# A fused attention and mixture-of-experts layer on one core: the tile plan is made by five ages of rows, twelve of sixteen output pieces are finished beside tiles and one is left for the end

**Profiler page.** The page is one execution under the profiler, slowest core; times in us unless marked ns, Lnnn a source line. Parts: engine busy times, 40 slices in busy tenths (PEclk is TensorE's granted clock), DMA queues, the critical chain, the costliest instruction groups (busy, mean ns, idle before and its releaser), DMA issues.

```text
span 797.4 us, 18678 instructions
## 1 busy us (share of the span) xinstructions
PE 760.5 (95%) x5787; PEld 441.6 (55%) x5787; DVE 500.7 (63%) x1502; ACT 464.0 (58%) x881; POOL 280.8 (35%) x444
## 2 busy tenths in 40 slices
PE   6899999999999999999999999999999999999980
PEld 3333333433333433333433333889999999999980
DVE  2676566787765687766677897556653333333766
ACT  2668668558668657667667766343343343343454
POOL 2132132041366131266131276123454222222445
PEclk9999999999999999999999999999999999999995
DMA  6002900000013000013000012966898886678847
GB/s 169 1 2 65 306 2 1 1 1 29 15 41 134 1 2 15 20 42 115 1 1 1 2 54 90 306 204 180 267 269 292 265 241 210 222 210 265 267 152 246
DMA packets 61761, 93.89 MB, mean 118 GB/s; under 512 B 10272, under 2 KB 32640, under 8 KB 61536
## 3 DMA queue, kind: packets, MB, share of 16 engines
q1 hardware_dynamic: 53792, 73.74, 30.5%
q0 software_dynamic: 6480, 17.83, 5.9%
q10 hardware_dynamic: 1392, 1.12, 0.5%
HBM read 69.45 MB, written 23.22 MB: 116 GB/s over the span
## 4 chain that ended last, share of the span: by engine, by line
PE 86%; DVE 6%; POOL 2%; issue 2%; DMA 2%; SPq 1%; ACT 0%; ACTq 0%; POOLq 0%; DVEq 0%
PE scores L734 19%; PE scores L821 16%; PE scores L833 15%; PE acc L755 15%; PE scores L665 4%; PE misc L682 3%; DVE p_sb L1162 2%; PE misc L659 2%; PE scores L808 2%; PE misc L670 2%; PE misc L639 1%; PE misc L689 1%; POOL expert_in_scratch L1431 1%; PE misc L676 1%; PE misc L634 1%
## 5 line engine op out<-in xcount | busy, mean ns | idle before, releaser
L869 ACT ACTIVATE p_sb<-scores 128x1024 f32<-128x1024 f32 (+3 forms) x384 | 293.7, 820 | 132.2 <-PE scores L734 131.2
L1162 DVE TENSOR_SCALAR p_sb<-p_sb 128x1024 f32<-128x1024 f32 (+3 forms) x384 | 225.3, 603 | 92.7 <-ACT p_sb L869 88.7
L1412 POOL TENSOR_SCALAR_AFFINE_SELECT p_sb<-p_sb 128x256 f32<-128x256 f32 x256 | 113.1, 457 | 285.8 <-DVE p_sb L1162 285.5
L734 PE MATMUL scores<-heads 32*128 32x512 f32 (+3 forms) x1536 | 193.1, 536 | 1.6 <-DVE heads L1030 1.6
L755 PE MATMUL acc<-p_sb,v_aug 128*17 128x512 f32 (+3 forms) x1536 | 161.0, 492 | 0.1
L970 ACT ACTIVATE x_t<-scores,b_t 128x128 f32<-128x128 f32 x284 | 81.1, 368 | 103.9 <-PE scores L821 103.3
L833 PE MATMUL scores<-w_sb,x_t 128*128 x568 | 134.3, 380 | 0.0
L1458 POOL DMA_INDIRECT expert_out_scratch<-x_in,dest x71 | 69.5, 979 | 176.0 <-DVE dest L1323 109.0
L734 PEld LDWEIGHTS scores<-heads 32*128 32x128 f32 x1536 | 70.8, 183 | 82.4 <-issue 47.2
L833 PEld LDWEIGHTS scores<-w_sb,x_t 128*128 128x128 f32 x568 | 102.5, 190 | 11.1
L1330 DVE TENSOR_TENSOR x_t<-scores,b_sb 128x256 f32<-128x256 f32 x71 | 30.1, 424 | 124.4 <-PE scores L833 122.1
(11 more groups left out here) (178 smaller groups left out, 711.2 us busy)
## 6 DMA issues: line engine op xcount, KB each, us to landing
w_sb<-in_L_ffn_W_dram SPq DMA_DIRECT2D x32, 512.0 KB, 4.5
heads<-in_L_ffn_W_dram SPq DMA_DIRECT2D x23, 512.0 KB, 4.4
v_aug<-in_L_ffn_W_dram SPq DMA_DIRECT2D x12, 512.0 KB, 4.4
z<-in_L_ffn_W_dram SPq DMA_DIRECT2D x12, 512.0 KB
kr<-expert_in_scratch SPq DMA_DIRECT2D x36, 130.0 KB, 2.2
latent<-expert_in_scratch SPq DMA_DIRECT2D x35, 130.0 KB, 3.1
p_sb<-expert_out_scratch SPq DMA_DIRECT2D x16, 256.0 KB, 3.7
out_dram<-p_sb SPq DMA_DIRECT2D x16, 256.0 KB, 4.1
```

Of the source, the lines that this page charges most:

```text
L734: mm = nc.tensor.matmul(scores[:, SCORES_AT[b, u + j // 2] % S_SLOTS, j % 2, o:CHUNK], heads[rows, g % 2, 1, kt * P:(kt + 1) * P], heads[r ...
L869: nc.scalar.activation(p_sb[:, u % P_SLOTS, :, o:CHUNK], scores[:, SCORES_AT[b, u] % S_SLOTS, :, o:CHUNK], ACT.Exp, scale=SCALE).then_inc( ...
L1162: nc.vector.tensor_scalar(pp, pp, EXP_LO, EXP_HI, ALU.max, ALU.min).then_inc(s_clip, 1)
L1412: nc.gpsimd.affine_select(out=pp, in_=pp, compare_op=ALU.is_ge, fill=0.0, base=0, pattern=[[0, 2], [1, P]], channel_multiplier=-1).then_in ...
```

**Timings so far.**

| what | value |
|---|---|
| median of 3 runs | 798.04 us |
| the profiled execution | 799.14 us |
| its span in the profile | 797.4 us |
| TensorE busy | 760.5 us, 95% |
| VectorE busy | 500.7 us, 63% |
| ScalarE busy | 464.0 us, 58% |
| GpSimd busy | 280.8 us, 35% |
| end of the last matmul, by the chain of waits | 775.47 us |
| last tile's rows: median from issue of the indirect store to landing | 2.5 us |
| load of a half piece from the scratch, median to landing | 3.8 us |
| one 128x2 addition in the plan (DVE), median | 164 ns |
| one 128x480 comparison in the plan (DVE) | 651 ns |

**Computes.**

```python
def attn(x, W_DQ, W_UQ, W_QR, W_DKV, W_UK, W_UV, W_KR, W_O):
    c_q, c_kv = x @ W_DQ, x @ W_DKV
    Q = concat([heads(c_q @ W_UQ), rope(heads(c_q @ W_QR))])     # 16 + 8 per head
    K = concat([heads(c_kv @ W_UK), broadcast(rope(x @ W_KR))])
    V = heads(c_kv @ W_UV)
    scores = where(causal, clip(Q @ K.T, -80.0, 80.0), -inf)
    return (softmax(scores / sqrt(24.0)) @ V) @ W_O
def ffn(x, Wg, W1, b1, W2, b2):
    p, i = top_k(softmax(x @ Wg), 2)
    return sum_over_k(p[k] * (relu(x @ W1[i[k]] + b1[i[k]]) @ W2[i[k]] + b2[i[k]]))
x = layernorm(x + attn(x, ...))
x = layernorm(x + ffn(x, ...))
```

**Change tried.** The plan is made in three parts in place of two. `plan_two`, in units 2 to 17 of the last batch's attention, plans the tiles that are full with rows of the first two batches; `plan_three`, from unit 60 as before, fills up to 41 tiles with rows of the third; `plan_rest`, beside tiles 13 to 25, plans the other 30 tiles by four ages of rows. All rows of the first two batches are then done by tile 49, those of the first three by tile 55, and those of all but the last piece by tile 67. The statistics of twelve pieces are taken beside tiles 54 to 67; pieces 12 to 14 are loaded once 67 tiles are stored, and piece 15 once all are. The number of tiles stays 71. Apart from that, TensorE waits for the unit matrix (`ident`) alone before the first transposes, and for the down weights (`wdown`) before the first product with them. In the diff, the removed body of `plan_stage` (it stands above), `plan_three` (the stages of before over `full2` as a start) and the middle stages of `plan_rest` (running sums, comparisons, look-ups of the same kind) are left out.

```diff
@@ -54,17 +54,19 @@
 SECOND = ((B - 1) * S * TOPK - E * (P - 1) + P - 1) // P
 THIRD = SECOND + ((B - 1) * S * TOPK - SECOND * P + E * (P - 1)) // P
 R_SLOTS, Y_SLOTS, W1_SLOTS, W1_AHEAD = 6, 4, 12, 8
-TAIL_TILES = 24
+TAIL_TILES = 28
 TAILS_AT = 20
 PIECE, PIECES = 2, TOKENS // (2 * P)
 OLD_PIECES, RING = 3 * (TOKENS // (2 * P)) // 4, 8
-EARLY = 8
-LOADS_AT = [THIRD + 7 + 3 * i // 4 for i in range(OLD_PIECES)]
-STATS_AT = {THIRD + 5 + i + (i > 3): i for i in range(EARLY)}
+FIRST_TWO = SECOND + E
+LAST_PIECE = ((TOKENS - 2 * P) * TOPK + E * (P - 1)) // P
+EARLY = OLD_PIECES
+STATS_AT = {FIRST_TWO + 5 + i + i // 4: i for i in range(EARLY)}
+LOADS_AT = [at + 2 for at in STATS_AT]
 RSTDS_AT = {at + 1: i for at, i in STATS_AT.items() if at + 1 < MOE_TILES}
 SHIFTS_AT = {at + 3: i for at, i in STATS_AT.items() if at + 3 < MOE_TILES}
 OUT_AT = {at + 4: i for at, i in STATS_AT.items() if at + 4 < MOE_TILES}
-LAST_BEHIND = 6
+OUT_FIRST = 8
 ROW = D + 4
 DUMMY = 4 * P
 ROWS_OUT = DUMMY + TOKENS
...
+FIRST_PLAN_AT, FIRST_STAGES, LAST_STAGES = 2, 6, 13
...
-TAIL += [step for k in range(PLAN_STAGES) for step in (("tile", 13 + k), ("plan", k))]
-TAIL += [("tile", n) for n in range(13 + PLAN_STAGES, TAIL_TILES)]
+TAIL += [step for k in range(LAST_STAGES) for step in (("tile", 13 + k), ("plan", k))]
+TAIL += [("tile", n) for n in range(13 + LAST_STAGES, TAIL_TILES)]
...
-        s_first = sem("first_constants_loaded")
+        s_ident, s_first = sem("identity_loaded"), sem("down_weights_loaded")
...
                         row = sp.value_load(tail_row[0:1, e:e + 1], min_val=0, max_val=SPARE - P)
                         sp.dma_start(xs_d[bass.ds(row, P), :], zero_rows).then_inc(tails_zero, 16)
                     if n == LOADS_AT[0]:
+                        all_stored(FIRST_TWO)
+                    if n == LOADS_AT[OLD_PIECES * 2 // 3]:
                         all_stored(THIRD)
                     for i in range(OLD_PIECES):
                         if n == LOADS_AT[i]:
                             piece_in(i)
-                for i in range(LAST_BEHIND):
+                for i in range(OUT_FIRST):
+                    piece_out(i)
+                all_stored(LAST_PIECE)
+                for i in range(OLD_PIECES, PIECES - 1):
+                    piece_in(i)
+                for i in range(OUT_FIRST, OLD_PIECES - 1):
                     piece_out(i)
                 all_stored(MOE_TILES)
-                for i in range(OLD_PIECES, PIECES):
-                    piece_in(i)
-                for i in range(LAST_BEHIND, PIECES):
+                piece_in(PIECES - 1)
+                for i in range(OLD_PIECES - 1, PIECES):
                     piece_out(i)
...
-                pe.wait_ge(s_first, 16 * 3)
+                pe.wait_ge(s_ident, 16)
                 for kind, n in PROLOGUE:
+                    if (kind, n) == ("c_t", 0):
+                        pe.wait_ge(s_first, 16 * 2)
                     if (kind, n) == ("kr", 0):
                         pe.wait_ge(s_setup, 3)
...
-                act.dma_start(ident[:], c_ident).then_inc(s_first, 16)
+                act.dma_start(ident[:], c_ident).then_inc(s_ident, 16)
                 act.dma_start(wdown[:, :, 0:LAT], w_dq.rearrange("(t p) n -> p t n", p=P)).then_inc(s_first, 16)
                 act.dma_start(wdown[:, :, LAT:P], w_dkv.rearrange("(t p) n -> p t n", p=P)).then_inc(s_first, 16)
...
                         if b == B - 1 and PLAN_AT <= u < PLAN_AT + PLAN_STAGES * PLAN_EVERY and (u - PLAN_AT) % PLAN_EVERY == 0:
-                            plan_stage((u - PLAN_AT) // PLAN_EVERY, False)
+                            plan_three((u - PLAN_AT) // PLAN_EVERY)
+                        if (b == B - 1 and FIRST_PLAN_AT <= u < FIRST_PLAN_AT + FIRST_STAGES * PLAN_EVERY
+                                and (u - FIRST_PLAN_AT) % PLAN_EVERY == 0):
+                            plan_two((u - FIRST_PLAN_AT) // PLAN_EVERY)
                         clip(b, u)
...
+                    plan_step(nc.vector.tensor_reduce(to, some, AX.X, ALU.add))
+
+                def picked(n, first, values, which):
+
+                    kinds = values.shape[-1]
+                    some = plan[:, 0:n * kinds].rearrange("p (a b) -> p a b", a=n)
+                    plan_step(nc.vector.tensor_tensor(some, iota[:, first:first + kinds].unsqueeze(1).to_broadcast([P, n, kinds]),
+                                                      which.unsqueeze(2).to_broadcast([P, n, kinds]), ALU.is_equal))
+                    plan_step(nc.vector.tensor_tensor(some, some, values.unsqueeze(1).to_broadcast([P, n, kinds]),
+                                                      ALU.mult))
+
+                def gathered(n, kinds, to):
+
+                    some = plan[:, 0:n * kinds].rearrange("p (a b) -> p a b", a=n)
+                    plan_step(nc.vector.tensor_reduce(to, some, AX.X, ALU.add))
+
+                def summed(end, lists, experts):
+
+                    v = end.rearrange("p (l e) -> p l e", l=lists)
+                    for e in experts:
+                        plan_step(nc.vector.tensor_tensor(v[:, :, e:e + 1], v[:, :, e:e + 1], v[:, :, e - 1:e], ALU.add))
+
+                a_, b_ = slice(0, E), slice(E, 2 * E)
+
+                def plan_two(stage):
+
+                    n, counts = SECOND, load[:, 0, :]
+                    te, rr, r128 = tile_expert[:, 0:n], tile_u[:, 0:n], t128[:, 0:n]
                     if stage == 0:
+                        plan_step(nc.vector.tensor_scalar(thr, iota[:, 0:NTHR], float(P), None, ALU.mult))
+                        regions(range(2))
+                        compare(counts, ALU.is_gt)
+                        plan_step(nc.vector.tensor_reduce(ceil2, over, AX.X, ALU.add))
                     elif stage == 1:
+                        compare(counts, ALU.is_ge)
+                        plan_step(nc.vector.tensor_reduce(full2, over, AX.X, ALU.add))
+                        plan_step(nc.vector.tensor_scalar(full2, full2, -1.0, None, ALU.add))
+                        plan_step(nc.vector.tensor_copy(ends[:, a_], full2))
+                    elif stage == 2:
+                        summed(ends[:, a_], 1, range(1, 5))
+                    elif stage == 3:
+                        summed(ends[:, a_], 1, range(5, E))
+                        plan_step(nc.vector.tensor_tensor(starts[:, a_], ends[:, a_], full2, ALU.subtract))
+                        shifts(row_shift[:, a_], starts[:, a_])
+                    elif stage == 4:
+                        reached(n, ends[:, a_], te)
+                        picked(n, 0, row_shift[:, a_], te)
+                    elif stage == 5:
+                        gathered(n, E, rr)
+                        plan_step(nc.vector.tensor_scalar(r128, iota[:, 0:n], float(P), None, ALU.mult))
+                        plan_step(nc.vector.tensor_tensor(rr, rr, r128, ALU.add))
+                        plan_step(nc.vector.tensor_scalar(r128, te, float(E), -float(E + 1), ALU.is_ge, ALU.mult))
+                        plan_step(nc.vector.tensor_tensor(te, te, r128, ALU.add))
+
...
+                def plan_rest(stage):
+
+                    n, kinds = NT - SECOND, 4 * E
+                    te, ru, rr, r128 = tile_expert[:, SECOND:NT], tile_u[:, 0:n], tile_r[:, 0:n], t128[:, 0:n]
+                    if stage == 0:
+                        regions(range(4))
+                        nc.vector.tensor_tensor(tail_row[:], load[:, 0, :], row_shift[:, a_], ALU.add).then_inc(tails_ready, 1)
+                        plan_step(nc.vector.tensor_tensor(bounds[:, a_], bounds[:, a_], full2, ALU.add))
+                        plan_step(nc.vector.tensor_tensor(ceil2, ceil2, bounds[:, a_], ALU.max))
+                    elif stage in (1, 2):
+                        compare(load[:, TILES - 2 if stage == 1 else 0, :], ALU.is_gt)
+                        plan_step(nc.vector.tensor_reduce(bounds[:, (2 + stage) * E:(3 + stage) * E], over, AX.X, ALU.add))
+                    elif stage == 3:
+                        plan_step(nc.vector.tensor_tensor(n_tiles, bounds[:, E:5 * E], bounds[:, 0:4 * E], ALU.subtract))
+                        plan_step(nc.vector.tensor_copy(ends, n_tiles))
+                        summed(ends, 4, range(1, 4))
+                    elif stage == 4:
+                        summed(ends, 4, range(4, E))
+                    elif stage == 5:
+                        for l in range(1, 4):
+                            plan_step(nc.vector.tensor_tensor(ends[:, l * E:(l + 1) * E], ends[:, l * E:(l + 1) * E],
+                                                              ends[:, l * E - 1:l * E].to_broadcast([P, E]), ALU.add))
...
+                    elif stage == 12:
                         plan_step(nc.vector.tensor_scalar(te, te, float(E - 1), None, ALU.min))
...
@@ -1387,16 +1493,18 @@
                     elif kind == "send":
                         send_off(B - 1, n)
                     elif kind == "plan":
```

(118 more changed lines are left out.)

**After the run.** The edit hardly moved the run time (-0.38%).

The changed kernel takes 794.49 us (median of 6 executions, 793.23 to 797.51), the kernel before 798.12 us (median of 6). The ratio is 0.9962, with a 95% interval of 0.9947 to 0.9976: faster by 0.4%. The prediction was 792.2 us.

What follows compares the result with a forecast made beforehand. The prediction took TensorE to bound the kernel until the last matmul at 775.47 us, then VectorE. Its terms, -6 (pieces) - 1 (start) + 1.2 (first plan), made about -6 us: 792.2 us, range 789.5 to 795.5.

Steps and rivals of the forecast that it cites:

- The pieces, 6 us: After the last matmul: seven of eight output pieces leave their place on VectorE, ending the kernel at about 791.3 us, 6 us won.
- the new limit: At the kernel's end: latency of the last store (landing near 780.5 us) and piece 15's load (784.3 us), no longer VectorE.
- The early start: At the kernel's start: transposes can begin 1.4 us earlier, of which later loads leave about 1 us won.
- The first part of the plan, 1.2 us: In 22 us where VectorE is already busy: added chained steps put 1.2 us on the path.
- the 33 steps and 7 us that were assumed: In the first plan: some 33 chained steps of 0.16 to 0.5 us each, about 7 us of VectorE.
- the buffers ahead of TensorE: During the first plan: these buffers take up most of its about 7 us of VectorE, leaving 1.2 us on the path.
- The longer plan beside tiles and the twelve pieces: Beside tiles, VectorE is busy for less than half the time, so the longer plan has room; no cost in the sum.
- The way to a slower kernel that was named: VectorE late for last-batch masks and clips, finer pieces holding up tiles: 9 us lost against 7 won, 800 us; slower 0.05.

**Why the prediction was right in its direction, and where its sum failed.**

The main cause of the gain is the order of the output pieces. With the plan in three parts and TensorE's first wait put back as it was, the kernel took 795.00 us with the new order of pieces and 801.03 us with the old one; by the ratios to the kernel before (0.9960 and 1.0034) that is 5.9 us. Before the change, VectorE went through eight pieces one after another when the last tile was done, at 1.9 to 2.3 us each; after it, three and, once a last load has landed, one. The predicted time was 792.2 us (range 789.5 to 795.5), the measured one 794.49 us: inside the range, faster as forecast, but with 3.6 us won where about 6 were summed. The terms, one by one:

- **The pieces, 6 us: right.** Traces say 5.6 us (21.9 to 16.4 us behind the last matmul), the runs 5.9. Also the new limit was named rightly: the last store and the load of the last piece. The load was put 8.8 us behind the last matmul and landed 788.46 - 779.43 = 9.0 us behind it. That this is so close is in part luck. The result weighed at 776.3 us, a microsecond to the store's issue and 2.5 us to its landing add up to 779.8 us, not to the 780.5 us that the prediction wrote; and in the changed kernel's trace the last store took 3.40 us to land, not 2.5. In the trace of the changed kernel with the first part of the plan moved to the batch before, the last indirect store took 2.40 us and the load behind it 3.37 us, one after the other. The Trainium skill, "DMA: Bandwidth & Descriptors", section "Anatomy of one DMA", puts about 2 us of fixed cost on a DMA of the GpSimd path, whatever its size, and most of it on the confirmation that the data has landed. The indirect store is of this path and carries 128 KB; its 2.40 us agree, the 3.40 us are more. By that page of the Trainium skill, a smaller last store would save little, which is an estimate; no run here tried one.
- **The early start (the first transposes begin before the down weights are in), 1 us: this step failed.** The first matmul did come 2.2 us earlier (4.41 against 6.60 us), more than the 1.4 us that the prediction took: it put the first rows at the median of four loads, near 5.2 us, and the first of the four landed by 4.3 us. With the clock kept, all later matmuls were 2.3 us ahead for 450 us. What was left out is the clock. In two of the four traces with the early start the granted clock fell to half (1.2 GHz), at 21.4 and at 24.1 us, for 6.8 and 13.6 us while TensorE was fully busy. That took back 2.6 us in one trace and 5.9 us in the other (from 0.9 to 6.7 us behind the kernel before); the second had already lost its start, from 2.4 us ahead, to longer waits for the first rows and to slower matmuls before 14 us. The early start alone on the kernel before took 800.33 us against 797.43. In none of four pairs of kernels did the start bring a gain that shows. The ratios to the kernel before, with it and without, are 0.9962 and 0.9960 in the changed kernel (794.49 and 795.00 us), 0.9957 and 0.9950 with the first plan moved, 1.0068 and 1.0034 with the old order of pieces, and 1.0042 and 1 with nothing else changed. Counting executions more than 3 us above the fastest of their kernel: 13 of 36 with the early start (four kernels), 4 of 94 without it (four kernels). The Trainium skill, "TensorE: Matmul & The Clock Gate", section "Part 1: The HAM clock gate", says that the same kernel comes to full clock at different moments in different runs, as its activity monitor does not start with the kernel. Two traces agree: in two kernels that are alike up to there, both with their first matmul at 5.65 us and no wait behind it, the first four products with the down weights took 1.92 us in one and 3.04 us in the other. That page of the Trainium skill also puts the cost of this first rise below 1% of a typical span. The two traces differ by 1.4 us at their matmul 30, 0.2% of 797 us, which agrees; the 2.6 and 5.9 us (0.3% and 0.7%) above were lost to a later fall.
- **The first part of the plan, 1.2 us: right in kind, too small by half.** The three-part plan alone, with the old start and the old order of pieces, costs 2.7 us in the time (ratio 1.0034). With a full clock, TensorE loses 2.2 us to it between 389 and 424 us, and in the profiled execution of the changed kernel 3.7 us, where an idle time of 2.16 us was followed by 3.4 us of half clock. In the two kernels with the old start and the first part of the plan unmoved, another 1.6 to 1.7 us went between 451 and 504 us, with 6.8 us of half clock where the kernel before has 3.4; whether that belongs to the plan is not shown. VectorE was busy for 17.59 of 20 us where the loss begins and, in the next stretch, for 9.10 of 10. The steps are 27 and take 7.4 us in all, near the 33 steps and 7 us that were assumed. What failed is how much of them reaches TensorE: the estimate trusted the buffers ahead of TensorE to take up most. The steps stand in program order before clips and the layer norm that TensorE waits for, and in the chain of waits one can read them as a row of pieces of 0.2 to 0.4 us. With these stages moved to units 72 to 87 of the batch before, the loss in that stretch was gone, 1.0 us was paid there instead, and the time was 793.39 us against 795.00 (ratios 0.9950 and 0.9960, with intervals that overlap).
- **The longer plan beside tiles and the twelve pieces: right that they have room.** From 504 to 771 us the matmuls go from 4.11 to 3.97 us behind, so neither costs TensorE anything. The way to a slower kernel that was named (VectorE late in the last batch, and tiles held up) came true in its first half, at 3.7 us at most, and not in its second.

The sum as measured: -5.9 + 2.7 + 0 = -3.2 us, against -3.6 us by the medians and 0.0038 x 798.1 = 3.0 us won by the ratio. The predicted -6 us took the right large term and missed two small ones, both in the direction of a faster kernel.

What stays open is what makes the clock fall after the early start. In all eight traces TensorE waits 1.6 us for the first heads, with the early start or without, and without it no clock fell there. Of the four traces with the early start, the two that kept the clock have two waits for the first rows, up to the start of the down-projection, and the two that lost it have three (5.1 and 6.1 us in all, against 4.5 and 4.9); four traces are too few to call that the cause, and no run here changed these waits one by one.

**What to carry to other kernels.**

Work that an engine does alone after the last matmul is worth moving. What it brings is the distance to the new end, and that end should be counted as a chain of transfers: here the store and the load that follow the last tile. What a stage of small chained operations costs is not read from the engine's average idle share: look in the chain of waits for what stands behind it in program order, and put it where nothing urgent does. The new place here was also one with a less busy VectorE (25.49 of 40 us before the change, against 22.19 of 30), so these runs do not tell the order from the share. Microseconds won before the first matmul are to be timed over many executions, since the granted clock can take them back: the early start alone is 2.3 us ahead in its one trace and 2.9 us slower in the median of ten.

**What the hardware showed that was not expected.**

The granted clock can stay at half while TensorE is busy without a gap: 13.6 us busy of 13.6 us at 0.50, from 24.1 us on, in a kernel with the early start; the stretch of the same kind in the profiled changed kernel lasted 6.8 us. With the first matmul at 4.1 to 4.4 us in place of 5.6 to 6.6 us, the share of executions more than 3 us above the fastest of their kernel went from 4 of 94 to 13 of 36, and the early start alone made an otherwise unchanged kernel slower in the median by 0.4%. And the start itself moves from one execution to the next: with the old waits the first matmul began at 6.60, 5.65, 5.65 and 6.28 us in four traces, just behind the landing of the second half of the down weights (6.55, 5.56, 5.56 and 6.20 us).
